# Graph kernel: the second projection unit's split goes ahead of kt and x1f, and the scores wait for it later

## What was changed

ACT copies the second unit's high part before kt's high part. VectorE subtracts its low part before x1f instead of after the second edges operation. TensorE waits for this low part ahead of the fourth chunk of the scores instead of ahead of the first.

```diff
                     if m % GROUP == 0:
                         pe.wait_ge(hu_lo[0], n[m + GROUP])
-                        pe.wait_ge(hu_lo[1], n[m + GROUP])
                     for c in range(C):
+                        if m % GROUP == 0 and c == C - 1:
+                            pe.wait_ge(hu_lo[1], n[m + GROUP])
                         for a, b in PASSES:
...
                 split_next(0)
+                if m < B - GROUP:
+                    act.wait_ge(hu_mm[1], n[m + 5])
+                    act.activation(hu_out(0, m + C, 1), by_graph(hu_ps[1][:, :]), ACT.Copy).then_inc(hu_hi[1], 1)
                 if 1 <= m <= B:
                     act.wait_ge(kt_mm, n[m])
                     act.activation(kt[:, 0, (m - 1) % 2, :], s_ps[(m - 1) % 2][:, 0:P], ACT.Copy).then_inc(kt_hi, 1)
-                if m < B - GROUP:
-                    act.wait_ge(hu_mm[1], n[m + 5])
-                    act.activation(hu_out(0, m + C, 1), by_graph(hu_ps[1][:, :]), ACT.Copy).then_inc(hu_hi[1], 1)
                 split_next(1)
...
                     dve.tensor_tensor(near[:, :], s[:, P:2 * P], p_sb[:, m % 2, P:2 * P], ALU.add).then_inc(gauss_arg, 1)
+                if m < B - GROUP:
+                    dve.wait_ge(hu_hi[1], n[m + 5])
+                    rest(hu_out(1, m + C, 1), by_graph(hu_ps[1][:, :]), hu_out(0, m + C, 1)).then_inc(hu_lo[1], 1)
                 if 2 <= m <= B + 1:
...
-                if m < B - GROUP:
-                    dve.wait_ge(hu_hi[1], n[m + 5])
-                    rest(hu_out(1, m + C, 1), by_graph(hu_ps[1][:, :]), hu_out(0, m + C, 1)).then_inc(hu_lo[1], 1)
                 if 1 <= m <= B:
```

## The computation

```python
z_l, z_g, v = h @ W_lang.T, h @ W_grav.T, h @ W_V.T
zn  = z_l / max(norm(z_l), EPS)
A_l = max(zn @ zn.T, 0) * not_eye
d2  = max(sq + sq.T - 2 * z_g @ z_g.T, 0)            # sq = sum(z_g * z_g)
A_g = exp(-d2 / (2 * sigma * sigma)) * not_eye
K   = w_l * row_stochastic(A_l * adj) + (1 - w_l) * row_stochastic(A_g * adj)
x   = layernorm(x + (K @ v) @ W_O.T)
x   = layernorm(x + einsum('bnf,nm->bmf', x, adj * adj) + bias)
```

## Where the time went without the edit

| what | before |
|---|---|
| median of 3 runs | 1304.51 us (1303.02 to 1304.65) |
| span of the profiled execution | 1302.4 us |
| mean granted TensorE clock | 0.992 |
| PE busy | 1250.2 us, 96% |
| DVE busy | 1137.8 us, 87% |
| ACT busy | 631.4 us, 48% |
| POOL busy | 716.2 us, 55% |
| chain that ended last | PE 87%, DVE 9%, issue 4% |

### Its profile

One profiled execution on the slowest core, in us unless ns is written; L12 is line 12 of the kernel. 1 busy time (PEld: TensorE's weight loads), 2 busy tenths in 40 slices (PEclk: granted clock), 3 DMA queues, 4 the chain that ended last, 5 costly groups with the idle time before them and its releaser, 6 DMA issues.

```text
span 1302.4 us, 22602 instructions
## 1 busy us (share of the span) xinstructions
PE 1250.2 (96%) x6422; PEld 1052.3 (81%) x6422; DVE 1137.8 (87%) x3244; ACT 631.4 (48%) x1318; POOL 716.2 (55%) x1547
## 2 busy tenths in 40 slices
PE   9999999999999999999999999999999999999994
PEld 8888888888888888888888888888888888888872
DVE  5489889899889899888998988998988988988986
ACT  5445454454454455444545454544454544554442
POOL 3255556555556555546555546556555556555553
PEclk9999999999999999999999999999999999999996
DMA  8102222212222211222211222211222211221101
GB/s 300 33 17 89 90 89 97 89 45 75 89 96 89 89 56 65 89 97 89 89 64 57 89 97 89 89 68 52 89 97 89 89 75 46 89 97 58 65 28 46
DMA packets 42696, 105.48 MB, mean 81 GB/s; under 512 B 3504, under 2 KB 3632, under 8 KB 38576
## 3 DMA queue, kind: packets, MB, share of 16 engines
q1 hardware_dynamic: 42672, 105.20, 22.6%
HBM read 71.63 MB, written 33.55 MB: 81 GB/s over the span
## 4 chain that ended last, share of the span: by engine, by line
PE 87%; DVE 9%; issue 4%; POOL 0%; ACT 0%; POOLq 0%; DVEq 0%
PE hu_ps L317 33%; PE v_ps L327 21%; PE s_ps L365 14%; PE l_ps L381 7%; PE kv_ps L355 5%; DVE x1f L633 3%; DVE hu L519 1%; PE s_ps L396 1%; PE s_ps L394 1%; PE s_ps L392 1%; PE s_ps L401 1%; DVE edges L626 1%; DVE scores L617 1%; PE s_ps L306 1%; PE kv_ps L306 1%
## 5 line engine op out<-in xcount | busy, mean ns | idle before, releaser
L317 PE MATMUL hu_ps<-ht,u_w 128*128 128x512 f32 x1902 | 474.5, 391 | 0.0
L317 PEld LDWEIGHTS hu_ps<-ht,u_w 128*128 128x128 f32 x1902 | 349.3, 188 | 66.0
L327 PE MATMUL v_ps<-vo_w,ht 128*128 128x512 f32 x1536 | 384.2, 399 | 0.0
L327 PEld LDWEIGHTS v_ps<-vo_w,ht 128*128 128x128 f32 x1536 | 279.0, 188 | 54.4
L365 PEld LDWEIGHTS s_ps<-hu,ht 128*128 128x128 f32 x1536 | 198.7, 191 | 49.2 <-issue 41.6
L365 PE MATMUL s_ps<-hu,ht 128*128 128x256 f32 x1536 | 206.3, 284 | 29.8 <-DVE hu L519 29.8
L474 ACT ACTIVATE p_sb<-s_ps 128x256 f32<-128x256 f32 x128 | 49.2, 385 | 330.9 <-PE s_ps L365 330.9
L678 POOL TENSOR_TENSOR ht<-xt,ht 128x512 fp32r<-128x512 f32 x128 | 171.5, 1352 | 5.0 <-ACT ht L434 5.0
L519 DVE TENSOR_TENSOR hu<-hu_ps,hu 128x512 fp32r<-128x512 f32 x254 | 170.3, 671 | 3.7 <-ACT hu L460 3.4
L718 POOL TENSOR_SCALAR var_eps<-moments 128x2 f32<-128x2 f32 (+1 forms) x129 | 29.9, 232 | 253.2 <-DVE moments L612 253.2
L652 DVE TENSOR_TENSOR res<-kv_ps,xn 128x512 f32<-128x512 f32 x128 | 88.1, 688 | 74.7 <-PE kv_ps L355 74.6
(11 more groups left out here) (115 smaller groups left out, 1978.7 us busy)
## 6 DMA issues: line engine op xcount, KB each, us to landing
xt<-xt_dram SPq DMA_DIRECT2D x32, 1024.0 KB, 6.4
xn<-x_dram SPq DMA_DIRECT2D x32, 1024.0 KB, 5.4
out_dram<-y SPq DMA_DIRECT2D x128, 256.0 KB, 2.0
xt<-w_lang_dram SPq DMA_DIRECT2D x4, 256.0 KB, 4.2
xt<-w_grav_dram SPq DMA_DIRECT2D x1, 1024.0 KB, 7.7
xn<-w_v_dram SPq DMA_DIRECT2D x1, 1024.0 KB, 10.0
xn<-w_ot_dram SPq DMA_DIRECT2D x1, 1024.0 KB, 12.1
bias<-bias_dram SPq DMA_DIRECT2D x1, 256.0 KB, 9.5
```

Source lines behind the costliest of these rows:

```text
L317: mm = pe.matmul(ps[:, :], u_w[:, a, kind, row_at[d] + c - d, :], ht[:, b, (m // C) % 2, d, :, :], start=(d == 0 and (a, b) == PASSES[0]), ...
L327: mm = pe.matmul(v_ps[:, :], ht[:, a, (m // GROUP) % 2, c, m % GROUP, :], vo_w[:, b, c, :], start=(c == 0 and (a, b) == PASSES[0]), stop=( ...
```

## Timing with the edit

Run time went down by 2.3%.

| what | before | after |
|---|---|---|
| median, 4 runs each | 1304.02 us (1303.02 to 1304.65) | 1273.32 us (1272.89 to 1274.53) |
| ratio, 95% interval | | 0.9765 [0.9751, 0.9779] |
| span of the profiled execution | 1302.4 us | 1271.0 us |
| mean granted TensorE clock | 0.992 | 0.991 |
| PE busy | 1250.2 us, 96% | 1245.6 us, 98% |

The kernel is 30.70 us faster (1304.02 - 1273.32).

A forecast was written before the change was run, and what follows sets the result against it. TensorE, busy for 96% of the span, was taken to bound the kernel; 1304.5 - 29.8 = 1274.7 us, with likeliest a little over 1 us coming back at l1, gave 1276 us, range 1271 to 1287.

The forecast's parts named there:

- The pause lay wholly on the path: TensorE's wait for the low part at a group's first scores, 30 times, 29.8 us in all, nearly all goes.
- What comes back: At l1, asked for about 1.0 us earlier: 0 to 0.3 us at 30 group starts, likeliest a little over 1 us.
- the edges operation might get shorter: On VectorE at group starts, edges (1.38 us in the slot shown) may fall behind GpSimd's two splits and shorten.
- The slack of coef: The later edges delays coef, which has about 2 us of slack in ordinary slots.
- The way to a slower kernel: Low part stretched to about 1.4 us beside GpSimd, l1 waits 1.5 us per group start: about 1320 us; slower, chance 0.03.

## Looking back

### Why the prediction was right

- **The main cause.** At 30 group starts TensorE stood for about 1 us, 29.8 us in all, ahead of the first graph's scores, because VectorE made the low part of the previous slot's second projection unit only after x1f and an edges operation. The change brings that low part 1.73 us before the kv product ends, and the pause is zero in the profile after. The time fell from 1304.02 to 1273.32 us, by 30.70 us. The dose confirms it: with the old order and the wait moved by a quarter of the scores (to the second chunk) the wait was 16.5 us and the kernel took 1292.63 us.

- **The pause lay wholly on the path: right, but it was worth more than its idle time.** TensorE is busy for 96% of the span, so the sum simply took the 29.8 us of idle time off 1304.5 and gave 1274.7. By the start times TensorE lost 34.7 us between the kv product (K times v, the matmul just ahead) and the scores, and 2.1 us more in the scores themselves, 36.8 us in all. Either the later wait or the new order takes nearly all of it away alone: with the later wait alone the kernel took 1276.77 us, with the order alone 1273.37 us, with VectorE's order alone 1273.60 us. The prediction counted both parts as help for one pause and didn't say that one alone was enough. VectorE's move is the one that counts; ACT's gave nothing measurable on top of it.

- **VectorE's own saving was not the gain.** Its busy time fell by 31.7 us, which looks like the gain by chance. In the kernel with the later wait alone it fell by only 8.0 us (1137.8 to 1129.8), and 27.64 us were gained.

- **What comes back: more than was allowed, and in another place.** The prediction allowed a little over 1 us for l1, the second layer's matmul. It would be asked for 1.0 us earlier, at 708.75, only 0.2 us after x1's low part was to end (708.56). It waits no longer than before (8.0 us, 3 times). In the slot shown x1's low part begins 0.79 us behind the kv product's end instead of 1.37 us, and takes 0.67 us where it took 1.32 us beside GpSimd's work. The prediction thought that the edges operation might get shorter; it still took 1.38 us, and x1f, ahead of it, went from 1.42 to 0.77 us. With the old order kept and only the wait moved, l1 does wait: 30 more waits of its weight loads, 7.9 us, mostly hidden.

- **What did come back.** It is 6.1 us at the transpose of the inverse norm, which GpSimd makes (3.1 us of it shows as idle time). At 14 of the 30 group starts, every second one for most of the run, GpSimd stands idle for 0.7 to 1.1 us just before it begins on the inverse norm (sq_floor is its first step), for nothing that the profile shows, in both kernels (14.0 us before, 13.5 us after). TensorE's own pause hid this; now TensorE comes 1.15 us earlier, and the late transposes are those of just these 14 group starts. The prediction didn't look at that chain. The two lines are those of the kernel before and of the kernel after:

```profile
POOL sq_floor L702 <- issue: 14.0, 14, 1.1
...
POOL sq_floor L703 <- issue: 13.5, 14, 1.0
```

- **The slack of coef ran out, at no cost.** The prediction gave coef, the factors from GpSimd with which VectorE mixes K, about 2 us of slack in ordinary slots against the later edges operation. At the group starts it is gone: VectorE waits for coef 20.4 us in 31 waits, where it waited 0.3 us once. No wait of TensorE came of it: its weight load for the matrix made from coef waits 0.6 us, once, in both kernels.

```profile
DVE kmix L585 <- POOL coef L743: 20.4, 31, 0.7
```

- **Part of the closeness is luck.** The forecast gain was 28.5 us (1304.5 - 1276) and the measured one 30.70 us. The pause was worth 7.0 us more than was taken for it (36.8 against 29.8), and 4.8 us more came back than was allowed (6.1 against about 1.3); the two largely cancel. The other 0.5 us between 1276 and 1273.32 is the median before, 1304.02 over all runs where the sum began at 1304.5.

- **The way to a slower kernel didn't happen.** It needed the low part itself to stretch to 1.4 us beside GpSimd's split. It took 0.68 us there. The Trainium skill, page "SBUF — State Buffer", section "Who interferes with whom", says that a VectorE instruction with at most one SBUF input (outside two-port modes) doesn't contend with GpSimd, and that one with two SBUF inputs does when GpSimd reads SBUF. The rows here agree: the low part of hu reads PSUM and one SBUF operand and ranges from 650 to 693 ns over its runs of the kernel after; the edges operation reads two SBUF operands and took 1.38 us beside the split, 0.28 us in the median. x1f reads one SBUF operand and was stretched all the same before the change (1.42 us where it took 0.55 us elsewhere); whether it ran in a two-port mode, no run here shows.

### What to carry to other kernels

When the busiest engine stands at one point of a pipeline, look at what the engine that releases it does just before. An instruction that is wanted soon and finds its inputs ready goes ahead of those wanted later, and where another engine's contention stretches the neighbours, prefer to put it there if it is itself not touched. A wait moved to the first instruction that needs the data hides the same pause with less code, but leaves the late producer in place: here 27.6 of some 31 us, and the next consumer then began to wait. Try the parts of a combined change alone, since one of them may do it all.

### What was not expected of the hardware

- **Here, who came first was slowed least.** With the new order x1's low part began at 689.88, just before GpSimd's third split at 689.96: VectorE took 0.67 us and the split 1.75 us. In the kernel before the split came first (706.72, 1.29 us; x1's low part at 707.24, 1.32 us). Over the whole kernel x1's low part went from 134.1 to 87.4 us and GpSimd's splits from 171.5 to 185.0 us, while the first of VectorE's two diagonal operations, a little later in its order, grew from 35.5 to 75.2 us. The contention moved rather than went. Little of it reached TensorE: the inverse norm was ready 6.20 us after the kv product's start before and 6.30 us after, in the mean of 30 group starts.
- **A short stop can show as busy time.** In the kernel with the later wait alone the profile lists no wait at the scores, yet their twelve matmuls take 1.72 us where they took 1.60 us; the stop of about 0.12 us was counted as the matmuls' own time. It sits where the wait stands: the tenth of the twelve, the first of the fourth chunk, took 0.38 us in the mean of the group starts, the others 0.28 us.
